# A decoder megakernel: ternary weights are rounded inside an attention block, and the quantised feed-forward spreads its normalising and rounding over three engines

**Profiler page.** One profiled execution on the slowest core, in us unless ns is written; L12 is line 12 of the kernel. 1 busy time (PEld: TensorE's weight loads), 2 busy tenths in 40 slices (PEclk: granted clock), 3 DMA queues, 4 the chain that ended last, 5 costly groups with the idle time before them and its releaser, 6 DMA issues. The chain is left out here.

```text
span 1558.3 us, 26085 instructions
## 1 busy us (share of the span) xinstructions
PE 1257.4 (81%) x8850; PEld 752.1 (48%) x8851; DVE 840.2 (54%) x1883; ACT 759.1 (49%) x1473; POOL 279.8 (18%) x491
## 2 busy tenths in 40 slices
PE   4849999999999757974446999789875299999992
PEld 2313444444444245433125553554363299999991
DVE  4868777777777035336899545653255122322323
ACT  2815777777777713553654668235520033333330
POOL 1831222222222201102000000211023401111110
PEclk8958999999999967997558999989985599999996
DMA  5670312331230042000001000060026201111115
GB/s 198 210 225 15 70 36 69 74 72 33 73 70 16 13 122 90 1 1 21 1 0 32 1 2 1 27 230 1 5 61 196 86 28 37 37 34 37 37 33 170
DMA packets 63104, 96.09 MB, mean 62 GB/s; under 512 B 11057, under 2 KB 51923, under 8 KB 61459
## 3 DMA queue, kind: packets, MB, share of 16 engines
q1 hardware_dynamic: 56214, 78.14, 17.1%
q0 software_dynamic: 4672, 14.50, 2.8%
q10 hardware_dynamic: 2112, 2.10, 0.4%
HBM read 65.15 MB, written 29.17 MB: 61 GB/s over the span
## 5 line engine op out<-in xcount | busy, mean ns | idle before, releaser
L816 DVE CUSTOM_DVE_ANT_0 faded_scores_sb<-banks,inner_sb 128x1024 f32<-128x1024 f32 x256 | 304.5, 1223 | 102.2 <-PE banks L647 101.1
L915 ACT ACTIVATE xt_sb<-banks 128x512 f32<-128x512 f32 x344 | 179.0, 604 | 73.4 <-PE banks L654 73.4
L654 PE MATMUL banks<-q_stack_sb,k_stack_sb 99*128 99x128 bf16 (+3 forms) x960 | 181.0, 297 | 5.8 <-ACT xt_sb L915 2.6
L647 PE MATMUL banks<-k_stack_sb,q_stack_sb 96*128 96x512 bf16 (+3 forms) x704 | 163.9, 339 | 13.7 <-POOL ident_b_sb L744 9.4
L654 PEld LDWEIGHTS banks<-q_stack_sb,k_stack_sb 99*128 99x128 bf16 x960 | 71.7, 97 | 158.9 <-ACT xt_sb L915 66.6
L2074 PEld LDWEIGHTS banks<-slots_xt_sb,tile_w_sb 128*128 128x128 f32 x1248 | 146.6, 193 | 3.3 <-issue 1.4
L2074 PE MATMUL banks<-slots_xt_sb,tile_w_sb 128*128 128x128 f32 x1248 | 146.9, 276 | 1.0 <-DVE tile_b_sb L2172 1.0
L2086 PE MATMUL banks<-experts_w_sb,xt_sb 128*128 x624 | 141.2, 379 | 1.3 <-issue 1.3
L2086 PEld LDWEIGHTS banks<-experts_w_sb,xt_sb 128*128 128x128 f32 x624 | 115.5, 190 | 15.8 <-issue 1.7
L2120 ACT ACTIVATE slots_xt_sb<-banks 128x256 f32<-128x256 f32 x39 | 14.9, 383 | 213.9 <-PE banks L2060 213.9
L915 ACT ACTIVATE probs_sb<-banks 128x512 f32<-128x512 f32 x168 | 87.3, 605 | 34.2 <-PE banks L654 34.2
(11 more groups left out here) (303 smaller groups left out, 2081.8 us busy)
## 6 DMA issues: line engine op xcount, KB each, us to landing
experts_w_sb<-in_L_ffn_W SPq DMA_DIRECT2D x16, 1024.0 KB, 11.8
k_stack_sb<-k_parts SPq DMA_DIRECT2D x48, 256.0 KB, 4.9
q_stack_sb<-q_parts SPq DMA_DIRECT2D x96, 128.0 KB, 3.4
q_parts<-parts_sb SPq DMA_DIRECT2D x16, 384.0 KB, 2.7
k_parts<-parts_sb SPq DMA_DIRECT2D x16, 384.0 KB, 3.4
slots_x<-zeros_sb POOLq DMA_DIRECT2D x1, 5031.0 KB, 21.8
slots_x_sb<-slots_x SPq DMA_DIRECT2D x39, 129.0 KB, 2.0
xt_sb<-outputs_y SPq DMA_DIRECT2D x8, 512.0 KB, 6.5
```

The source lines that it names most:

```text
L647: last = pe.matmul(k.ps[:, 2 * (tile % 2) + half, lo - half * G:hi - half * G], stacks.q[0:ROWS, g % 3, version, h, j * P:(j + 1) * P], st ...
L654: return pe.matmul(k.ps[:, bank, at:at + hi - lo], stacks.k[0:ROWS + PARTS, g // 2 % 2, version, h, kt * P:(kt + 1) * P], stacks.q[0:ROWS ...
L816: dve.tensor_tensor_reduce(out=junk[:, tile % 2, :], in0=tile_scores(tile), in1=inner[:, window(tile)], scale=1.0, scalar=-3.0e38, op0=ALU ...
L915: act.activation(out, k.ps[:, bank_of((exp_done, u + 1)), :], ACT.Exp).then_inc(exp_done, 1)
```

**Starting point.**

| what | value |
|---|---|
| median of 3 runs | 1556.93 us (1554.15 to 1557.86) |
| span of the profiled execution | 1558.3 us |
| PE busy | 1257.4 us (81%) |
| DVE busy | 840.2 us (54%) |
| ACT busy | 759.1 us (49%) |
| GpSimd (POOL) busy | 279.8 us (18%) |
| 720 to 733 us (weight block) | PE 0.59, DVE 7.98, ACT 3.90, GpSimd 0.00 us busy |
| 733 to 751 us (normalising) | PE 0.00, DVE 16.25, ACT 8.20, GpSimd 0.00 us busy |
| 751 to 803 us (up projection) | PE 32.84, DVE 46.97, ACT 42.30 us busy, granted clock 0.53 |
| 812 to 845 us (down projection) | PE 26.01, DVE 28.74, ACT 16.37 us busy, granted clock 0.91 |

**Reference program.**

```python
x = x + _L0_xattn_ref(_layernorm(x), ctx_1024, ctx_1024, ...)   # 16 heads, 77 context rows
x = x + _L0_ffn_ref(_layernorm(x), L0_ffn_w1, L0_ffn_b1, L0_ffn_w2, L0_ffn_b2)
...
def rmsnorm(x):
    return x * jax.lax.rsqrt(jnp.mean(x * x, axis=-1, keepdims=True) + EPS)
def act_quant(x):
    scale = 127.0 / jnp.clip(jnp.max(jnp.abs(x), axis=-1, keepdims=True), 1e-05)
    q = jnp.clip(jnp.round(x * scale), -128.0, 127.0) / scale
    return x + jax.lax.stop_gradient(q - x)
def weight_quant(w):                                   # w1 is 1024 x 256, w2 is 256 x 1024
    scale = 1.0 / jnp.clip(jnp.mean(jnp.abs(w)), 1e-05)
    q = jnp.clip(jnp.round(w * scale), -1.0, 1.0) / scale
    return w + jax.lax.stop_gradient(q - w)
def bitlinear(x, w, b):
    return jnp.einsum('bsd,fd->bsf', act_quant(rmsnorm(x)), weight_quant(w)) + b
h = bitlinear(x, w1, b1)
h = jax.nn.gelu(h, approximate=False)
return bitlinear(h, w2, b2)
```

**Change tried.** The block for the weights goes. Their absolute sums are taken by ACT within units 4 and 5 (counted from 0) of the first cross attention, one small product adds them over the partitions into unused columns of a score bank, and GpSimd rounds both matrices after its last peak split, in three operations each, in place. In the feed-forward, ACT writes the even tiles of the normalised x and GpSimd the odd ones; the mean square comes from the variance instead of from squares; GpSimd rounds x and adds the output bias to x within the up loop; the two scales of a rounding are multiplied once for all tiles; and of the first step of rounding h, DVE does the even tiles and ACT the odd ones. The core of the diff (the whole of `quantise_weights`, shown above, is taken out and not repeated):

```diff
+                if i == TOTALS and ternary is not None:
+                    pe.wait_ge(summed, 3)
+                    pe.matmul(k.ps[:, 2 * set_of(t, half), 510:512], ones[:, :], part[:, :], start=True, stop=True)
...
                 pool.wait_ge(peaks_split, t + 1)
+            if ternary is not None:
+                rounds = Steps(pool, rounded)
+                pool.wait_ge(scaled, 1)
+                for i in range(2):
+                    raw = ternary.raws[i]
+                    rounds.did(pool.tensor_scalar(raw, raw, wsc[:, i:i + 1], ROUND, ALU.mult, ALU.add))
+                    rounds.wait()
+                    rounds.did(pool.tensor_scalar(raw, raw, ROUND + 1.0, ROUND - 1.0, ALU.min, ALU.max))
+                    rounds.wait()
+                    rounds.did(pool.tensor_scalar(ternary.quants[i], raw, -ROUND, 1.0, ALU.add, ALU.mult))
...
+            if ternary is not None:
+                dve.memset(ones[:, :], 1.0).then_inc(summed, 1)
...
                 bank = 2 * set_of(t, half)
+                if n == TOTALS and ternary is not None:
+                    own.did(dve.tensor_scalar(mean[:, :], k.ps[:, bank, 510:512], 1.0 / (F * D), 1e-5, ALU.mult, ALU.max))
...
+                if n == 8 and ternary is not None:
+                    own.wait()
+                    dve.reciprocal(wsc[:, :], mean[:, :]).then_inc(scaled, 1)
+                    dve.wait_ge(scaled, 1)
+                    own.did(dve.reciprocal(ternary.winv[:, :], wsc[:, :]))
...
                 copy_mix(n - 1)
                 if n == 3:
                     copy_q(KD * 2 + n)
+                if n in (4, 5) and ternary is not None:
+                    i = n - 4
+                    later.wait(act)
+                    act.activation(ternary.quants[i], ternary.raws[i], ACT.Abs, accum_out=part[:, i:i + 1]).then_inc(summed, 1)
...
             own.did(dve.tensor_scalar(scl, scl, 127.0, None, ALU.mult))
             own.wait()
+            dve.tensor_tensor(steps, scl, rms_, ALU.mult).then_inc(scaled, 1)
...
+
+        def y_ready(eng, t):
+
+            eng.wait_ge(odd_y if t % 2 else even_y, t // 2 + 1)
...
-            own.did(dve.tensor_copy(identb[:, :], k.ident[:, :]))
-            own.wait()
+                own.wait()
             for t in range(NT):
                 own.did(dve.bn_aggr(mv[:, t, :], k.stats[:, t, :]))
             own.wait()
             dve.tensor_scalar(var, mv[:, :, 1], LN_EPS, None, ALU.add).then_inc(var_ready, 1)
             dve.wait_ge(std_ready, 1)
             root(own, rstd, ss, var, scl, t1, std)
-            for t in range(NT):
-                dve.tensor_scalar(y[:, t, :], k.x[:, t, :], mv[:, t, 0:1], rstd[:, t:t + 1],
-                                  ALU.subtract, ALU.mult).then_inc(normalised, 1)
-            for t in range(NT):
-                dve.wait_ge(normalised, t + 1)
-                own.did(dve.tensor_reduce(peak[:, t:t + 1], y[:, t, :], AX, ALU.max, apply_absolute_value=True))
-            own.wait()
-            dve.wait_ge(x_squared, NT)
-            dve.tensor_scalar(var, ss, 1.0 / D, LN_EPS, ALU.mult, ALU.add).then_inc(squared, 1)
+            dve.scalar_tensor_tensor(out=shift, in0=mv[:, :, 0], scalar=-1.0, in1=rstd, op0=ALU.mult,
+                                     op1=ALU.mult).then_inc(shifts_ready, 1)
+            own.did(dve.tensor_tensor(t1, mv[:, :, 1], rstd, ALU.mult))
+            own.wait()
+            own.did(dve.tensor_tensor(t1, t1, rstd, ALU.mult))
+            own.wait()
+            dve.tensor_scalar(var, t1, LN_EPS, None, ALU.add).then_inc(squared, 1)
             dve.wait_ge(rms_ready, 1)
             root(own, rms, ss, var, scl, t1, std)
+            for t in range(NT):
+                y_ready(dve, t)
+                own.did(dve.tensor_reduce(peak[:, t:t + 1], y[:, t, :], AX, ALU.max, apply_absolute_value=True))
+            own.wait()
             quant_scales(own, peak, rms, winv[:, 0:1])
 
-            def quantise_x(t):
-                wait(dve, x_turned, t - 1)
-                own.did(dve.tensor_scalar(xr[:, t % 2, :], y[:, t, :], rms[:, t:t + 1], scl[:, t:t + 1],
-                                          ALU.mult, ALU.mult))
-                own.wait()
-                dve.tensor_scalar(xq[:, t % 2, :], xr[:, t % 2, :], ROUND, -ROUND, ALU.add, ALU.add).then_inc(xq_ready, 1)
-
-            quantise_x(0)
-            quantise_x(1)
+            def highest(t):
+                dve.wait_ge(gelu_done, t + 1)
+                own.did(dve.tensor_reduce(peak2[:, t:t + 1], hh[:, t, :], AX, ALU.max, apply_absolute_value=True))
+
             dve.wait_ge(loaded, 32)
             for t in range(NT):
                 dve.wait_ge(up_ready, t + 1)
                 wait(dve, gelu_done, t - 1)
                 dve.scalar_tensor_tensor(out=pre[:, t % 2, :], in0=k.ps[:, 2 + 2 * (t % 2):4 + 2 * (t % 2), :].rearrange("p a n -> p (a n)"),
                                          scalar=xinv[:, t:t + 1], in1=b1b[:, :], op0=ALU.mult, op1=ALU.add).then_inc(pre_ready, 1)
-                if t + 2 < NT:
-                    quantise_x(t + 2)
                 if t > 0:
-                    dve.wait_ge(gelu_done, t)
-                    own.did(dve.tensor_reduce(peak2[:, t - 1:t], hh[:, t - 1, :], AX, ALU.max, apply_absolute_value=True))
-            dve.wait_ge(gelu_done, NT)
-            own.did(dve.tensor_reduce(peak2[:, NT - 1:NT], hh[:, NT - 1, :], AX, ALU.max, apply_absolute_value=True))
+                    highest(t - 1)
+            highest(NT - 1)
             own.wait()
             dve.wait_ge(h_squared, NT)
             dve.tensor_scalar(var, ss2, 1.0 / F, LN_EPS, ALU.mult, ALU.add).then_inc(squared, 1)
             dve.wait_ge(rms_ready, 2)
             root(own, rms, ss, var, scl, t1, std)
             quant_scales(own, peak2, rms, winv[:, 1:2])
+            dve.wait_ge(scaled, 2)
 
             def quantise_h(t):
+                if t % 2 == 0:
+                    wait(dve, hq_ready, t - 1)
+                    dve.tensor_scalar(pre[:, 0, :], hh[:, t, :], steps[:, t:t + 1], ROUND, ALU.mult, ALU.add).then_inc(even_h, 1)
+                dve.wait_ge(odd_h if t % 2 else even_h, t // 2 + 1)
                 wait(dve, h_turned, t - 1)
-                own.did(dve.tensor_scalar(pre[:, t % 2, :], hh[:, t, :], rms[:, t:t + 1], scl[:, t:t + 1],
-                                          ALU.mult, ALU.mult))
-                own.wait()
-                dve.tensor_scalar(hq[:, t % 2, :], pre[:, t % 2, :], ROUND, -ROUND, ALU.add, ALU.add).then_inc(hq_ready, 1)
-
-            for t in range(NT):
-                own.did(dve.tensor_tensor(k.x[:, t, :], k.x[:, t, :], b2b[:, :], ALU.add))
-            own.wait()
+                dve.tensor_scalar(hq[:, t % 2, :], pre[:, t % 2, :], -ROUND, None, ALU.add).then_inc(hq_ready, 1)
+
             quantise_h(0)
             quantise_h(1)
             for t in range(NT):
                 if t + 2 < NT:
                     quantise_h(t + 2)
+                dve.wait_ge(x_biased, t + 1)
                 dve.wait_ge(down_ready, t + 1)
                 dve.scalar_tensor_tensor(out=k.x[:, t, :], in0=k.ps[:, 6 + t % 2, 0:D], scalar=xinv[:, t:t + 1],
                                          in1=k.x[:, t, :], op0=ALU.mult, op1=ALU.add).then_inc(added, 1)
+
+        @block.gpsimd
+        def _(pool):
+            own = Steps(pool, pool_own)
+            pool.memset(rounding[:, :], ROUND).then_inc(constants, 1)
+            pool.tensor_copy(identb[:, :], k.ident[:, :]).then_inc(constants, 1)
+            pool.wait_ge(shifts_ready, 1)
+            for t in range(1, NT, 2):
+                pool.tensor_scalar(y[:, t, :], k.x[:, t, :], rstd[:, t:t + 1], shift[:, t:t + 1],
+                                   ALU.mult, ALU.add).then_inc(odd_y, 1)
+            pool.wait_ge(even_y, NT // 2)
+            pool.wait_ge(odd_y, NT // 2)
+            pool.wait_ge(scaled, 1)
+            pool.wait_ge(loaded, 32)
+            for t in range(NT):
+                own.did(pool.tensor_scalar(xr[:, t % 2, :], y[:, t, :], steps[:, t:t + 1], ROUND, ALU.mult, ALU.add))
+                own.wait()
+                wait(pool, x_turned, t - 1)
+                pool.tensor_scalar(xq[:, t % 2, :], xr[:, t % 2, :], -ROUND, 1.0, ALU.add, ALU.mult).then_inc(xq_ready, 1)
+                pool.wait_ge(xq_ready, t + 1)
+                pool.tensor_tensor(k.x[:, t, :], k.x[:, t, :], b2b[:, :], ALU.add).then_inc(x_biased, 1)
 
         @block.scalar
         def _(act):
             act.wait_ge(var_ready, 1)
             act.activation(std, var, ACT.Sqrt).then_inc(std_ready, 1)
-            for t in range(NT):
-
-                act.wait_ge(normalised, t + 1)
-                wait(act, x_squared, t - 1)
-                act.activation(scr[:, t % 2, 0:D], y[:, t, :], ACT.Square, accum_out=ss[:, t:t + 1]).then_inc(x_squared, 1)
-            act.wait_ge(squared, 1)
-            act.activation(std, var, ACT.Sqrt).then_inc(rms_ready, 1)
+            act.wait_ge(shifts_ready, 1)
```

(98 more changed lines are left out.)

**Outcome.** The edit saved 1.6% of the run time.

The changed kernel takes 1530.17 us (median of 4 runs, 1529.95 to 1534.34) where the kernel before takes 1557.39 us (4 runs, 1554.15 to 1559.1). The ratio is 0.9835, with a 95% interval of 0.9819 to 0.9852: 25.7 us off by the ratio, between 23 and 28 (the two medians differ by 27.2). That is 1.65%, clear of noise and under 2%. The prediction was 1531 us.

A forecast was written before the change was run, and what follows sets the result against it. The prediction held that no engine alone bounds this part, which runs as a line of blocks. Terms 13.0 + 4 + 1 + 5.2 + 3.3 - 0.3 = 26.2 us took 1556.9 to 1530.7; predicted 1531 us, range 1522 to 1541.

The forecast's parts named there:

- the weight block: Before the feed-forward: DVE is held from 720.40 to 733.49 us by summing and rounding weights; removing this gains 13 us.
- normalising: Feed-forward, 736.61 us to the first rounded tile at 751.0: 14.4 us falls to about 10, so 4 gained.
- the stage that finds the scales of h: Ahead of the second rounding: bias additions of 5.46 us move to GpSimd, one small product is added; 5.2 us gained.
- the up projection: DVE's 2.97 us a tile falls only to 2.9, held by a two-tile loop; 1 us gained in all.
- the down projection: DVE's 1.84 us a tile gives way to ACT's copy and half a rounding, about 1.62; 3.3 us gained.
- the overlapped writes: In normalising: the 5.3 us of peaks run while ACT and GpSimd still write; part of the 4 us gained.
- the squares that are gone: In normalising: squares and the wait for them disappear; part of the 4 us gained.
- a two-tile loop of 5.8 us: Up projection: 2.0 us from ACT's copy to the biased sum at the half clock closes this loop, 2.9 a tile.
- its rounding was taken at 1.06 us: Down projection: ACT does half of a 1.06 us rounding besides its 1.02 us copy, about 1.62 us a tile.
- the six roundings of the weights: GpSimd, cross attention, from 674.6 us: 15 us at its copy's rate, hidden; 35 at its two-input add's, overrunning by 9.
- a GpSimd at twice the add's time: Strongest way to slower: roundings take 70 us, up tiles 4.5 us each, about 1599 us in all; chance of slower 0.02.
- 0.3 predicted: Cross attention: cost of the absolute sums in ACT's 2.0 us gaps and the six roundings on GpSimd, taken as 0.3 us.

**Why the prediction was right, and where its terms were off.**

**The main cause is serial time taken off a line of blocks, and the larger single piece of it is the weight block.** The weights were summed and rounded in a block during which the other work stood still; the change puts this work on ScalarE and GpSimd inside the cross attention, where they had idle time. With that part of the change alone the kernel took 1543.79 us instead of 1555.38, ratio 0.9922, and the gap between the output projection and the feed-forward fell from 13.7 to 0.56 us. The prediction put it at 13 us; the trace of the whole change gives 13.4 (13.7 less 0.3).

**The other half is the feed-forward.** With that part alone the kernel took 1538.92 us instead of 1555.38, ratio 0.9893; 13.9 us of that gain lie in its stages and 2.7 outside them, where nothing was changed. Of the change in its stages, by the means of two profiles of each kernel, normalising gives 3.8 us (4 predicted), the stage that finds the scales of h, the output of GELU, 5.5 (5.2), as its bias additions of 5.46 us went to GpSimd, the up projection 2.2 (1) and the down projection 1.4 (3.3).

**Normalising: the size was right, one reason was not.** The prediction named both the overlapped writes and the squares that are gone. With the 16 tiles of the normalised x written by VectorE again and still no squares, the stretch took 18.23 us, against 17.25 before and 13.41 with the change. The writes are the gain. The squares ran on ScalarE beside VectorE's writes and peaks and ended 3.5 us before the last peak, so nothing waited for them. In the timelines of the kernel before, the peaks end at 747.09 us and the read of the last sum of squares at 743.55:

```profile
741.79 5.30 DVE L1409 TENSOR_REDUCE f_small_sb<-f_y_sb 128x1 f32<-128x256 f32 x16
...
743.37 0.18 ACT L1473 ACTIVATION_READ_ACCUMULATOR f_scr_sb<-f_y_sb 128x1 f32 x1
```

**The up projection: the loop was read rightly, the clock was not.** The prediction found 2.0 us from ScalarE's copy over the products at the half clock to the biased sum, and said that this closes a two-tile loop of 5.8 us, which VectorE's lighter load can't shorten. The timeline of VectorE in the changed kernel has that loop, and a shorter one:

```profile
745.68 1.28 DVE L1422 SCALAR_TENSOR_TENSOR f_pre_sb<-banks,f_small_sb,f_b_sb 128x1024 f32<-128x1024 f32 x1 [1.41 <-PE banks L1536]
...
751.49 1.28 DVE L1422 SCALAR_TENSOR_TENSOR f_pre_sb<-banks,f_small_sb,f_b_sb 128x1024 f32<-128x1024 f32 x1 [0.82 <-PE banks L1536]
...
756.45 1.28 DVE L1422 SCALAR_TENSOR_TENSOR f_pre_sb<-banks,f_small_sb,f_b_sb 128x1024 f32<-128x1024 f32 x1
```

From 745.68 to 751.49 two tiles take 5.81 us, from 751.49 to 756.45 they take 4.96. The timeline of TensorE says what differs:

```profile
749.56 1.89 PE L1536 MATMUL banks<-w1q_sb,f_xqt_sb 128*128 128x512 bf16 x4 [1.13 <-ACT f_xqt_sb L1489]
...
755.37 1.04 PE L1536 MATMUL banks<-w1q_sb,f_xqt_sb 128*128 128x512 bf16 x4 [1.38 <-ACT f_xqt_sb L1489]
```

Four products take 1.89 us at 1.2 GHz and 1.04 at 2.4. While VectorE was the limit, a higher clock bought little: the kernel before took 47.76 us at granted clocks of 0.57 and 0.50 in the halves and 48.34 at 0.50 in both. With VectorE unloaded the stage follows the clock: 46.26 us at 0.57 and 0.65 and 45.34 at 0.65 and 0.73 in two executions of the changed kernel, 44.53 at 0.65 and 0.81 with the feed-forward part alone. The prediction held the half clock for all tiles and so counted 1 us instead of about 2.

**The down projection: the step that failed.** The prediction divided the work among the engines, found ScalarE the busiest at 1.62 us a tile and took that for the pace. Measured were 1.77 (3.53 a pair), though ScalarE's own work was 3.08 a pair, less than the 3.24 predicted. The pace was set by a loop between VectorE and TensorE, which their timelines in the changed kernel show:

```profile
805.31 0.48 DVE L1450 SCALAR_TENSOR_TENSOR x_sb<-banks,f_small_sb,x_sb 128x256 f32<-128x256 f32 x1 [0.67 <-PE banks L1556]
805.71 0.74 DVE L1438 TENSOR_SCALAR f_pre_sb<-f_h_sb,f_small_sb 128x1024 f32<-128x1024 f32 x1
806.49 0.69 DVE L1441 TENSOR_SCALAR f_hq_sb<-f_pre_sb 128x1024 bf16<-128x1024 f32 x1
...
807.24 0.62 PE L1547 MATMUL banks<-f_identb_sb,f_hq_sb 128*128 128x128 bf16 x8 [0.72 <-DVE f_hq_sb L1441]
807.70 1.04 PE L1556 MATMUL banks<-w2q_sb,f_hqt_sb 128*128 128x256 bf16 x8
...
808.84 0.48 DVE L1450 SCALAR_TENSOR_TENSOR x_sb<-banks,f_small_sb,x_sb 128x256 f32<-128x256 f32 x1 [0.67 <-PE banks L1556]
```

The sum of an odd tile into x (805.31) waits for its product; behind that sum VectorE makes both rounding steps of an even tile (805.71, 806.49); TensorE, in the order of its program, turns that even tile (807.24) ahead of the product of the next odd tile (807.70); and the next odd sum (808.84) waits for that product, 3.53 us after the one before. ScalarE is not in this loop: its copy for the product at 807.70 ended at 807.44, and ahead of its next copy it waits 0.46 us for the turned tile.

With the first of the two steps put ahead of the wait, and no other work altered, a pair took 2.97 to 3.10 us, about ScalarE's own work, and the projection 28.09 us instead of 31.07 and 29.81. One price inside ScalarE's load was low, too: its rounding was taken at 1.06 us, which is the mean of its GELU over 1024 elements and not in the rows that the prediction points at, and measured 1.23. The total was not low, since neighbouring operations of ScalarE start about 0.1 us before the one ahead ends. The Trainium skill ("ScalarE: Activation LUTs", What ACT_TABLE_LOAD costs) states that each per-partition pointer operand of an activation adds about 93 ns; this one has two, its scale and its bias, and the trace agrees: 1234 ns in the mean beside 1056 for GELU, which has neither.

**GpSimd was faster than its bounds.** The prediction held the six roundings of the weights between 15 us (its copy's rate) and 35 us (its two-input add's) and named a GpSimd at twice the add's time as the way to a slower kernel. They took 11.8 us, under the lower bound, 1.89 to 1.97 each for 2048 elements or 0.92 to 0.96 ns an element, against 2.8 for the two-input add (726 ns for 256). The Trainium skill ("GPSIMD Engine Reference", Engine selection) has two-input elementwise operations about twice slower than VectorE's and one-input ones roughly at line rate. On the first the trace agrees: 16 additions of 128x256 took 11.03 us on GpSimd and 5.46 on VectorE. For one input the trace has GpSimd at 1.5 times VectorE's time, 1892 ns against 1227, as these groups of the kernel before and of the changed kernel show:

```profile
L1317 DVE TENSOR_SCALAR w_raw_sb<-rawtmp_sb 128x2048 f32<-128x2048 f32 x2 | 2.5, 1227 | 0.1
...
L1183 POOL TENSOR_SCALAR w_raw_sb<-w_raw_sb 128x2048 f32<-128x2048 f32 x2 | 3.8, 1892 | 0.2
```

In the up projection GpSimd's three operations take 1.6 us of a tile of 2.9, and it waits for TensorE:

```profile
L1470 POOL TENSOR_SCALAR f_xq_sb<-f_xr_sb 128x256 bf16<-128x256 f32 x16 | 6.5, 403 | 12.2 <-PE banks L1526 11.7
```

That is a group of the changed kernel: 11.7 us of idle time before it, ended by the transposes that free its buffer.

**The cross attention: a later end that was mostly chance.** In the first pair of profiles it ended 2.6 us later after the change. The kernel before, profiled again, shows the same fall of the clock from 1.0 to 0.50 in its last 7 us; of the eight profiles only the first one of the kernel before has no fall there. Among profiles with that fall, the attention takes 81.36 us (twice) without the weights' work in it and 81.69 to 81.87 (five profiles) with it: the work costs 0.3 to 0.5 us there, for 0.3 predicted. Without the fall it took 79.53.

**The sum.** By the means of two profiles of each kernel the stretch from projection to feed-forward's end went from 125.0 to 98.8 us, 26.2 less; minus 0.4 for the attention that is 25.8, and the ratio gives 25.7. The 26.2 us predicted had the down projection too high by 1.9 and the up projection too low by 1.2, and these partly cancel: that the total came within 0.5 us is in part luck.

**What stays open.** Behind the feed-forward, where nothing was changed, the two profiles of before take 713.6 and 711.3 us and the six of the other kernels 705.3 to 710.2. Whether some of this follows from the change or all of it is chance was not settled. Nor was it settled whether the higher clock in the up projection with the feed-forward part alone comes from the longer idle time of TensorE ahead of it or is chance; it is one profile.

**What to carry to other kernels.**

In a program of serial blocks, first look for a block that only prepares data, and for an engine that is idle in an earlier block: moved there, nearly its whole length is gained, here 13 us for 0.4. When a loop is shared out among engines, don't stop at the busiest one: follow one tile through every wait and every engine's order of work, for a step queued behind another tile's wait can make a loop longer than any engine's load, and moving one such step was worth 1.7 to 3 us here. Judge an edit of a few microseconds by the length of its own stage, since untouched stages moved by up to 8 us between executions.

**What the runs showed of the hardware that was not expected.**

- GpSimd's two-operation tensor_scalar with one input took 0.92 to 0.96 ns an element over 2048 elements, a third of the 2.8 to 2.9 of two-input operations (726 ns for 256 elements, 1476 for 512).
- TensorE's granted clock at one and the same place of the program differs between executions: at the end of the cross attention 1.0 in one profile of the unchanged kernel and 0.50 in the other, and the stage took 1.8 us longer in the second.
